# Four gathers of cache blocks without the wait for the first weights

### What does this kernel compute?

```python
x = x + einsum('bct,bcd->bdt', x, weights0[cond])          # layer 0
k, v = rope(rms(x @ Wk.T)), x @ Wv.T                       # layer 1 (q likewise)
blk = take_along_axis(block_tables, pos // 16, axis=1)
k_blocks = k_blocks.at[blk, :, pos % 16, :].set(k)         # the written blocks
v_blocks = v_blocks.at[blk, :, pos % 16, :].set(v)
k_all, v_all = k_blocks[block_tables], v_blocks[block_tables]
...                                                        # window attention, layers 2 and 3
```

### What was edited?

POOL drops its wait for the loads of the first weights (`w0_in`) in front of the four gathers. It still waits for the block indices from DVE. Nothing else is edited.

```diff
             pool.wait_ge(S["dve_tab"], 1)
-            pool.wait_ge(S["w0_in"], 16 * 2 * BPT)
             for j in BASE:
                 for dst, src in ((blk_k, k_by_block), (blk_v, v_by_block)):
                     g.indirect_dma_start(dst[:, j, :], None, src, bass.IndirectOffsetOnAxis(ap=w_idx[:, j:j + 1], axis=0),
                                          bounds_check=CACHE - 1, oob_is_err=False).then_inc(S[f"blk_in{j}"], 16)
```

### Where does the old version spend its time?

The page is one execution under the profiler, slowest core; times in us unless marked ns, Lnnn a source line. Parts: engine busy times, 40 slices in busy tenths (PEclk is TensorE's granted clock), DMA queues, the critical chain, the costliest instruction groups (busy, mean ns, idle before and its releaser), DMA issues.

```text
span 544.8 us, 11871 instructions
## 1 busy us (share of the span) xinstructions
PE 418.4 (77%) x3585; PEld 310.9 (57%) x3585; DVE 385.8 (71%) x1411; ACT 312.2 (57%) x945; POOL 197.3 (36%) x302
## 2 busy tenths in 40 slices
PE   0052689836476474877999997999997999997997
PEld 0042578725354243654775775775775775775676
DVE  6688779998689754747747777746777756777732
ACT  1040444413523464757785897785897785897761
POOL 5037667664434567311007721007722031222000
PEclk9997789957899786879999999999999999999999
DMA  4589999679998799794859982759972756241011
GB/s 137 53 220 425 401 309 320 204 182 405 411 400 310 300 256 260 225 158 95 268 102 266 285 176 43 274 106 264 304 151 52 274 104 138 37 85 51 1 40 39
DMA packets 147142, 110.77 MB, mean 203 GB/s; under 512 B 115379, under 2 KB 129379, under 8 KB 141704
## 3 DMA queue, kind: packets, MB, share of 16 engines
q1 hardware_dynamic: 129408, 52.60, 37.4%
q0 software_dynamic: 11728, 52.59, 27.1%
q10 hardware_dynamic: 5944, 4.84, 3.4%
HBM read 93.08 MB, written 43.02 MB: 250 GB/s over the span
## 4 chain that ended last, share of the span: by engine, by line
PE 45%; DMA 20%; DVE 11%; ACT 8%; issue 7%; POOL 4%; ACTq 2%; SPq 1%; POOLq 0%; DVEq 0%
PE bank L794 10%; PE bank L775 8%; PE bank L763 7%; PE bank L713 5%; DMA arena<-block_rows 4%; PE bank L727 4%; ACT ring L1359 3%; PE bank L746 3%; DMA arena<-in_L_cond_k_blocks,slot_now 2%; PE bank L719 2%; DMA arena<-in_x 2%; ACTq L1217 2%; DMA arena<-merged_v,slot_now 2%; DMA arena<-in_L_cond_v_blocks,w_idx 2%; DMA arena<-v_keys 2%
## 5 line engine op out<-in xcount | busy, mean ns | idle before, releaser
L597 POOL TENSOR_TENSOR ring<-mask_wide,cols 128x176 f32<-128x176 f32 x128 | 63.3, 496 | 170.3 <-DVE ring L1125 159.0
L1359 ACT ACTIVATE ring<-ring 128x176 f32<-128x176 f32 x192 | 82.8, 432 | 66.3 <-DVE ring L1125 66.0
L1125 DVE CUSTOM_DVE_ANT_0 ring<-bank,ring 128x176 f32<-128x176 f32 x192 | 55.2, 337 | 58.4 <-PE bank L763 58.1
L1147 DVE TENSOR_SCALAR ring<-ring 128x176 f32<-128x176 f32 x256 | 81.6, 360 | 4.5
L775 PE MATMUL bank<-ident,ring 128*88 128x128 f32 x512 | 74.5, 284 | 7.8 <-ACT q_area L1369 6.8
L775 PEld LDWEIGHTS bank<-ident,ring 128*88 128x88 f32 x512 | 53.3, 126 | 28.4 <-DVE ring L1147 14.5
L763 PE MATMUL bank<-arena,qT_ph 32*64 32x176 f32 x1024 | 54.8, 329 | 5.4 <-DVE ring L1125 2.5
L763 PEld LDWEIGHTS bank<-arena,qT_ph 32*64 32x64 f32 x1024 | 33.3, 135 | 23.0 <-issue 11.2
L652 PE MATMUL bank<-wqkv,ring 128*128 128x256 f32 x128 | 34.3, 416 | 14.9 <-ACT ring L1260 14.9
L794 PE MATMUL bank<-ring,arena 88*64 88x128 f32 x512 | 36.8, 288 | 11.6 <-DMA arena<-v_keys 7.2
L794 PEld LDWEIGHTS bank<-ring,arena 88*64 88x64 f32 x512 | 28.8, 142 | 24.7 <-issue 16.7
(11 more groups left out here) (218 smaller groups left out, 866.6 us busy)
## 6 DMA issues: line engine op xcount, KB each, us to landing
arena<-v_keys SPq DMA_DIRECT2D x128, 88.0 KB
v_keys<-arena SPq DMA_DIRECT2D x36, 256.0 KB, 4.1
block_rows<-arena POOLq DMA_DIRECT2D x3, 2048.0 KB, 7.9
arena<-block_rows POOLq DMA_DIRECT2D x3, 2048.0 KB, 13.2
x_T<-ring SPq DMA_DIRECT2D x16, 256.0 KB, 4.0
q_T<-ring SPq DMA_DIRECT2D x16, 256.0 KB, 7.1
qT_ph<-q_T SPq DMA_DIRECT2D x8, 512.0 KB, 4.3
xT_ph<-x_T SPq DMA_DIRECT2D x16, 256.0 KB, 3.2
```

What stands on the lines that cost most here:

```text
L597: g.tensor_tensor(masks[b % 8], mask_wide[:, bass.ds(at, KEYS)], cols[:, 15:16].broadcast_to([P, KEYS]), op=ALU.add).then_inc(S["mask_read ...
L1125: v.tensor_tensor_reduce(out=shifted[b % 4][:, j, :], in0=bank[j][:, KEYS * i:KEYS * i + KEYS], in1=masks[b % 8], scale=-1.0, scalar=3.0e3 ...
L1147: v.tensor_scalar(normed[b % PR][:, j, :], probs[b % PR][:, j, :], p_inv[:, 2 * b + j:2 * b + j + 1], 1.0, ALU.mult, ALU.mult).then_inc(S[ ...
L1359: s_.activation(probs[b % PR][:, j, :], shifted[b % 4][:, j, :], ACT.Exp, scale=-1.0, bias=neg_max[:, 2 * b + j:2 * b + j + 1], accum_out= ...
```

### How long did it take before?

| | before |
|---|---|
| median of 3 runs | 545.53 us |
| lowest and highest | 541.23 and 549.19 us |
| profiled execution, its own time | 546.59 us |
| profiled execution, span of the trace | 544.8 us |
| busy share of the span | PE 77%, DVE 71%, ACT 57%, POOL 36% |
| DMA, mean over the span | 203 GB/s, 110.77 MB in 147142 packets |

### Faster or slower?

Slower: a run takes 1.4% more time than it did.

The kernel became slower by 1.4%: the median went from 545.26 us (541.23 to 549.19, 4 runs) to 553.26 us (551.01 to 555.46, 4 runs). The ratio is 1.0137, with a 95% interval from 1.0097 to 1.0177. The profiled execution took 553.85 us, and its span is 552.0 us against 544.8.

A forecast was written before the change was run, and what follows sets the result against it. The prediction took DVE as the next limit once POOL's gathers moved forward. Gains of 4.6 us (DVE's idle time) and 4 us (load of x), less 2 us for shared DMA engines, made about 6.5 us: 539 us, between 531 and 546.

The forecast's parts named there:

- The early start: POOL's first gather starts near 13 us instead of 35.19, 22 us earlier; sorted blocks there at about 35 instead of 54.84.
- 13 + 16 + 4: On POOL: first gather near 13 us, 16 us from first issue to last landing, 4 us of last copies.
- DVE is next: DVE, waiting for keys until 28.70 us, limits next; its 4.63 us idle before 57.73 goes, a gain of 4.6 us.
- 2 us lost to shared DMA engines: Gathers share DMA engines with the weight loads and the keys' round trip, on which DVE waits; estimated loss 2 us.
- The stores move forward too: Sorted blocks' stores move earlier; the 12.39 us load of x gives back about a third, 4 us.
- The way to a slower kernel that was held strongest: Gathers' 11.70 us transfer pushed into the keys' round trip; DVE starts at 40.4, not 28.7; kernel takes about 551 us.

### Why was the prediction wrong?

The prediction was a gain of about 6.5 us, to 539 us; the kernel lost 8 us, 553.26 against 545.26. The main cause is that the stores of the sorted blocks, 6 MB that follow the gathers on POOL, now run while the first weights are loaded, so that PE starts its rounds at 61.9 us instead of 34.4. With the stores alone made to wait for the weights, PE started at 45.5 and the kernel took 543.92 us.

**The early start: right, but half the size.** The gathers start 21.4 us earlier, near the 22 us forecast. The sorted blocks, forecast 20 us earlier at about 35 us (the forecast's own terms, 13 + 16 + 4, give 33), came at 44.8: the gathers, which now share the DMA engines with the weight loads, took 20.8 us for the first pair where they had taken 9.7.

**DVE is next, and its 4.6 us of idle time go: wrong for this kernel.** The forecast held everything but POOL fixed and took DVE's own work to be the next limit. But DVE's rounds need PE's, and PE's need the same weights that POOL had waited for. They landed at 61.9 us instead of 34.4, and DVE's idle time in front of the rounds rose from 4.6 to 11.2 us. With the four gathers early and only the stores waiting, DVE did become the limit: 0.27 us of that idle time was left, and the chain that ended last ran through the keys' return and DVE.

**2 us lost to shared DMA engines: this is the term that failed.** It was an estimate without a row behind it, and it was set on the keys' round trip alone; the delay of PE's start by the weight loads, which the same sentence names, got no price, and the stores were left out of it. The keys came back 5.5 us late, but that was not what bound: the wait for the weights put the first round's keys 13.3 us late. The weight loads consist of 128-byte pieces, and while POOL's stores of 16 KB per partition ran, they got through about one for one with POOL's packets: 340 pieces in 12 us, against 1508 in 6 us without POOL's traffic.

**The stores move forward too, which gives back 4 us: the gain came, and its price was missed.** From the first round's keys to the sixteenth's the kernel needed 50.1 us instead of 53.2, and 49.0 with the stores held, as PE waited less for x (2.9 and 0.2 us in all instead of 4.8). But the old wait had kept not only the gathers but also the stores behind them out of the time in which the weights are loaded. With the gathers early and the stores alone held, the kernel took 9.3 us less than with the change and 0.33% less than the kernel before (interval 0.06% to 0.60%). So the early gathers by themselves do no harm on balance; what they bring is nearer to 2 us than to 6.5, since they delay the weights by 11 us and the keys by 3.3.

**What the weights' share is.** With the weights loaded in runs of 2 KB instead of 128 B, which leaves out their diagonal places and alters nothing else, the changed kernel took 544.55 us, 8.7 us less: in the changed kernel the late weights are what binds. But the same loads made the kernel with the wait faster too, 539.85 us, and against that one the change still costs 4.7 us. There the keys came back to DVE 5.6 us late, and a load of x stood in SyncE's queue behind the adapter's small pieces. Both paths lie behind the weights; how the 8 us would divide among the three was not separated.

**The way to a slower kernel that was held strongest, about 551 us: near in time, wrong in path.** It put the whole transfer time of the gathers, 11.7 us, on the keys and DVE. With the stores held, DVE had its keys 3.3 us late and operations of 0.6 us stretched to 2.2 us beside POOL's copies, and the kernel was not slower than before. That the figure lies near 553 is luck.

What is not settled: with the stores in runs of 2 KB the small weight pieces came through three times as fast between 46 and 52 us (581 packets against 175), but PE started only 5.4 us earlier, and the median, 552.36 us, did not move measurably. That the stores cause the loss is shown; that the size of their packets is all of it is not.

### What carries over to other kernels?

A wait that looks needless may keep bulk transfers out of the time of a load in small pieces: before it is removed, list every transfer that will then run at once, those that follow the released ones too, and ask which engine starts on the smallest of them. Price such a meeting in packets as well as in bytes: here 340 pieces of 128 B took the 12 us in which 4.93 MB of stores passed. Where only the bulk stores do the harm, put the wait in front of them; here that kept the early gathers and took 9.3 us off the changed kernel, though only 0.33% off the one before.

### What did the runs show of the hardware?

- Three DMA queues with work moved 333, 338 and 340 packets in the same 12 us, although one's packets were over a hundred times as large as another's (14.8 KB against 128 B). With POOL's cut to about 3.3 KB on average, the queue of small pieces and POOL's still moved 581 and 625 in 6 us, but the third moved 1415.
- Loads of the same 512 KB were in at about 26 us in runs of 2 KB and at 34.4 in runs of 128 B, with no gathers and stores of POOL's beside them; with these it was 61.9 in runs of 128 B.
- Of the eight issues of these loads on ACT's queue the first four took at most 0.51 us each; among the others the longest took 7.36 us before the change and 10.53 us with the early gathers beside them.
- DVE operations of 0.62 and 0.55 us took 2.21 and 2.24 us while POOL's copies of 128 x 2048 ran, although the two shared no data. The Trainium skill, page "SBUF — State Buffer", section "SBUF: two separate sides", says that DVE and GpSimd share one pair of ports under an exclusive lock; these rows agree with that.
